# An orders change in the first of 16 attention heads, and new interleaving orders for the other 15

### What does this kernel compute?

```python
x = x + gnn(layernorm(x), edge_index, W, b)         # x [1250, 1024], 40000 edges
y = layernorm(x)[None]
q, k = rope(einsum('bsd,hdp->bhsp', y, Wq)), rope(einsum(..., Wk))   # 16 heads, P = 64
gv, go = gate(y, Wsel_v), gate(y, Wsel_o)           # sigmoid, the best 2 of 8 experts kept
v = einsum('bsd,bhse,hedp->bhsp', y, gv, Wv)
att = softmax(einsum('bhsp,bhtp->bhst', q, k) / 8)
o = einsum('bhst,bhtp->bhsp', att, v)
src2 = einsum('bhsp,bhse,hepd->bsd', o, go, Wo)
src = ln(y + src2); src = ln(src + relu(src @ W1 + b1) @ W2 + b2)
x = x + src
```

### What was edited?

The first head gets three lists of its own, for TensorE, VectorE and ScalarE. Its lists name two more steps: `choose` (the last four pieces of the gate choice, which stood ahead of the head, now inside it on VectorE) and `gates` (transposes of the gates on TensorE, their copy out of PSUM on VectorE, and the copy to DRAM and back on ScalarE). The transposed gates go through PSUM banks 0 and 1 and the first head's values through banks 7 and 6, where before both were different. The first projection waits for the weight chunks one by one. ScalarE scales four chunks, not two, ahead of the last high half of the front, and does the last exponential behind all chunks. The 15 later heads get new lists, of the same steps in another order. GpSimd waits once for all its padding writes.

```diff
         def tensor_order():
...
-                ("project", 0, 0), ("values", 0, 0), ("project", 0, 1), ("values", 0, 1), ("project", 0, 2), ("turn", 0, 0),
-                ("values", 0, 2), ("project", 0, 3), ("values", 0, 3), ("project", 0, 4), ("project", 0, 5), ("turn", 0, 1),
-                ("values", 0, 4), ("turn", 0, 2), ("project", 0, 6), ("turn", 0, 3), ("project", 0, 7), ("output", 3, 0),
...
+                ("project", 0, 0), ("values", 0, 0), ("project", 0, 1), ("project", 0, 2), ("values", 0, 1),
+                ("values", 0, 2), ("turn", 0, 0), ("turn", 0, 1), ("project", 0, 3), ("values", 0, 3), ("project", 0, 4),
+                ("turn", 0, 2), ("project", 0, 5), ("turn", 0, 3), ("project", 0, 6), ("project", 0, 7), ("values", 0, 4),
+                ("turn", 0, 4), ("turn", 0, 5), ("project", 0, 8), ("project", 0, 9), ("values", 0, 5), ("turn", 0, 6),
...
+        def first_tensor_order():
+
+            return [
+                ("project", 0, 0), ("project", 0, 1), ("values", 0, 0), ("project", 0, 2), ("project", 0, 3),
+                ("project", 0, 4), ("values", 0, 1), ("project", 0, 5), ("turn", 0, 0), ("turn", 0, 1), ("project", 0, 6),
+                ("gates", 0, 0), ("project", 0, 7), ("gates", 0, 1), ("project", 0, 8), ("turn", 0, 2), ("turn", 0, 3),
+                ("values", 0, 2), ("turn", 0, 4), ("values", 0, 3), ("turn", 0, 5), ("project", 0, 9), ("turn", 0, 6),
+                ("turn", 0, 7), ("values", 0, 4), ("turn", 0, 8), ("turn", 0, 9), ("rough", 0, 0), ("values", 0, 5),
+                ("rough", 0, 1), ("turn maxima", 0, 0), ("scores", 0, 0), ("rough", 0, 2), ("scores", 0, 1),
+                ("values", 0, 6), ("scores", 0, 2), ("rough", 0, 3), ("scores", 0, 3), ("values", 0, 7),
+                ("turn maxima", 1, 0), ("scores", 0, 4), ("scores", 1, 0), ("rough", 0, 4), ("values", 0, 8),
+                ("scores", 1, 1), ("rough", 0, 5), ("scores", 1, 2), ("values", 0, 9), ("turn maxima", 2, 0),
...
+        def first_vector_order():
+
+            return [
+                ("choose", 0, 0), ("project", 0, 0), ("low", 0, 0), ("project", 0, 1), ("choose", 0, 1), ("choose", 0, 2),
+                ("choose", 0, 3), ("low", 0, 1), ("values", 0, 0), ("project", 0, 2), ("project", 0, 3), ("low", 0, 2),
+                ("low", 0, 3), ("project", 0, 4), ("turn", 0, 0), ("low", 0, 4), ("low values", 0, 0), ("turn", 0, 1),
+                ("gates", 0, 0), ("project", 0, 5), ("project", 0, 6), ("turn", 0, 2), ("low", 0, 5), ("values", 0, 1),
+                ("low", 0, 6), ("turn", 0, 3), ("project", 0, 7), ("values", 0, 2), ("project", 0, 8), ("low", 0, 7),
+                ("turn", 0, 4), ("low values", 0, 1), ("turn", 0, 5), ("gates", 0, 1), ("low values", 0, 2), ("low", 0, 8),
+                ("project", 0, 9), ("turn", 0, 6), ("turn", 0, 7), ("low", 0, 9), ("values", 0, 3), ("turn", 0, 8),
...
+        def first_scalar_order():
+
+            return [
+                ("project", 0, 0), ("high", 0, 0), ("project", 0, 1), ("split", 0, 8), ("project", 0, 2), ("high", 0, 1),
+                ("project", 0, 3), ("high", 0, 2), ("high", 0, 3), ("project", 0, 4), ("project", 0, 5), ("turn", 0, 0),
+                ("high", 0, 4), ("turn", 0, 1), ("project", 0, 6), ("values", 0, 0), ("high", 0, 5), ("turn", 0, 2),
+                ("project", 0, 7), ("high", 0, 6), ("turn", 0, 3), ("high", 0, 7), ("turn", 0, 4), ("project", 0, 8),
+                ("values", 0, 1), ("values", 0, 2), ("turn", 0, 5), ("turn", 0, 6), ("turn", 0, 7), ("high", 0, 8),
+                ("project", 0, 9), ("high", 0, 9), ("values", 0, 3), ("turn", 0, 8), ("turn", 0, 9), ("split", 0, 9),
+                ("gates", 0, 0), ("turn maxima", 0, 0), ("weights", 0, 0), ("weights", 0, 1), ("weights", 0, 2),
+                ("values", 0, 4), ("weights", 0, 3), ("values", 0, 5), ("split", 0, 10), ("turn maxima", 1, 0),
+                ("weights", 0, 4), ("weights", 1, 0), ("values", 0, 6), ("values", 0, 7), ("weights", 1, 1),
+                ("values", 0, 8), ("weights", 1, 2), ("split", 0, 11), ("turn maxima", 2, 0), ("weights", 1, 3),
...
-        def values_bank(i):
-            return i % 2 if i < LATE_VALUES else 6 + i % 2
+        def values_bank(h, i):
+            return 7 - i % 2 if h == 0 else i % 2 if i < LATE_VALUES else 6 + i % 2
 
...
             return ap.rearrange("p a b -> p (a b)")
...
                 pool.memset(buf[:, :, T:PITCH], 0.0).then_inc(att_pads, 1)
...
             pool.memset(kb[P:P + 1, :, 0:T], SM).then_inc(att_pads, 1)
+            pool.wait_ge(att_pads, 10)
 
...
             for par in range(2):
...
                 choose_best(t - 1)
...
                     low_of_turned(t, NT, 4)
-            choose_second(NT - 2)
-            sigmoid(NT - 1)
-            choose_best(NT - 1)
-            choose_second(NT - 1)
-
             def take_goT(tiles):
...
                 return dve.tensor_copy(goT[:, first:first + n, :],
-                                       ps[:, 6 + first // 4 % 2, 0:n * T].rearrange("p (a b) -> p a b", a=n))
+                                       ps[:, first // 4 % 2, 0:n * T].rearrange("p (a b) -> p a b", a=n))
 
...
             dve.sem_inc(og_pair_ready, 2 * CH)
...
                     if h or i >= 2:
...
                     gate = gv[:, i:i + 1, ds(EX * h, EX)].rearrange("p o e -> p (o e)").unsqueeze(2)
-                    chain.step(dve.tensor_tensor(vprod[:, :, :], ps[0:T, values_bank(i), :].rearrange("p (e c) -> p e c", e=EX),
+                    chain.step(dve.tensor_tensor(vprod[:, :, :], ps[0:T, values_bank(h, i), :].rearrange("p (e c) -> p e c", e=EX),
                                                  gate.to_broadcast([T, EX, P]), ALU.mult))
...
                         .then_inc(v32_ready, 1)
...
                         dve.tensor_tensor(og_lo[:, j % 2, :, a, 0:T], og32[:, :, a * T:(a + 1) * T],
...
 
-                chain.enter(h, NT * 2 + NT * 2 + NCK * 3)
-                for what, j, n in vector_order():
+                if h:
+                    chain.enter(h - 1, NT * 2 + NT * 2 + NCK * 3)
+                for what, j, n in vector_order() if h else first_vector_order():
                     if what == "project":
...
                     if what == "low":
...
                         normalise(j)
...
                         gated(j)
-                    if what == "output" and (h or j < 3):
+                    if what == "output":
                         add_out(j, n)
-                    if what == "output" and h == 0 and (j, n) == (3, 0):
+                    if what == "choose":
+                        (choose_second, sigmoid, choose_best, choose_second)[n](NT - 1 if n else NT - 2)
+                    if what == "gates" and n == 0:
                         for par in range(2):
...
                             take_goT(tiles).then_inc(goT_ready, 1)
-                    if what == "output" and h == 0 and (j, n) == (3, 1):
+                    if what == "gates" and n == 1:
                         take_goT(range(8, NT)).then_inc(goT_ready, 1)
-                chain.leave(0)
-            chain.n += H * (NT * 2 + NT * 2 + NCK * 3)
+                if h:
+                    chain.leave(0)
+            chain.n += (H - 1) * (NT * 2 + NT * 2 + NCK * 3)
 
...
             dve.tensor_scalar(b1c[:, :], b1c[:, :], SQ, None, ALU.mult).then_inc(b1_ready, 1)
...
                 statistics(t)
...
                 if t == NT - 1:
-                    scale_chunk(0)
-                    scale_chunk(1)
+                    for c in range(4):
+                        scale_chunk(c)
                 high_of_turned(t, NT, 4)
-            scale_chunk(2)
-            scale_chunk(3)
-            exponential(NT - 1)
             for c in range(4, KD):
                 scale_chunk(c)
+            exponential(NT - 1)
 
...
                 def load_gates(j):
...
                     if j + 2 < NCK:
...
 
-                for what, j, n in scalar_order():
+                for what, j, n in scalar_order() if h else first_scalar_order():
                     if what == "project":
...
                     if what == "high":
...
                         high_values(n)
...
                         take_qkT(n)
+                    if what == "gates":
+                        act.wait_ge(goT_ready, 3)
+                        act.dma_start(goT_dram, flat(goT[:, :, :])).then_inc(goT_out, 16)
+
+                        act.wait_ge(goT_out, 16)
+                        load_gates(0)
+                        load_gates(1)
                     if what == "turn maxima":
-                        if h == 0 and j == 0:
-                            act.wait_ge(goT_ready, 3)
-                            act.dma_start(goT_dram, flat(goT[:, :, :])).then_inc(goT_out, 16)
-
-                            act.wait_ge(goT_out, 16)
-                            load_gates(0)
-                            load_gates(1)
                         take_maxima(j)
...
```

(113 more changed lines are left out.)

15 lines of the change are left out of this document (14 added, 1 removed).

### What did one profiled run look like?

How to read it: one execution, slowest core, us unless ns; L and a number is a source line. 1 busy time by engine, 2 the same in 40 slices (tenths; PEclk the granted TensorE clock), 3 DMA queues, 4 the chain that set the end, 5 groups by cost and what they waited for, 6 DMA issues and landing times.

```text
span 2956.7 us, 53718 instructions
## 1 busy us (share of the span) xinstructions
PE 2812.9 (95%) x20209; PEld 1607.7 (54%) x20209; DVE 1974.3 (67%) x4509; ACT 1331.7 (45%) x2609; POOL 411.6 (14%) x286
## 2 busy tenths in 40 slices
PE   4888978999999999999999999999999999999998
PEld 2444545555555555555555555555555555555544
DVE  7886785757575757575757575757575757575775
ACT  3433443535353535353535353535353535353454
POOL 1001021111010101010101010101010102020340
PEclk9999988999999999999999999999999999999999
DMA  4231235302020203030303030303030303030344
GB/s 133 83 83 54 85 101 101 81 20 81 20 81 19 82 17 83 16 85 15 86 15 86 15 86 15 86 15 86 15 86 15 86 14 87 13 88 12 96 102 114
DMA packets 94387, 181.66 MB, mean 61 GB/s; under 512 B 8451, under 2 KB 56119, under 8 KB 94013
## 3 DMA queue, kind: packets, MB, share of 16 engines
q1 hardware_dynamic: 46300, 121.19, 13.8%
q10 hardware_dynamic: 43664, 41.61, 5.8%
q0 software_dynamic: 4176, 15.49, 2.7%
HBM read 160.98 MB, written 22.40 MB: 62 GB/s over the span
## 4 chain that ended last, share of the span: by engine, by line
PE 76%; DVE 16%; issue 3%; ACT 2%; DVEq 2%; DMA 0%; POOL 0%; ACTq 0%; POOLq 0%
PE ps L1841 25%; PE ps L1808 25%; PE ps L1824 7%; PE ps L1907 4%; PE ps L1872 2%; DVE pT L1161 2%; PE ps L1891 2%; PE ps L1892 2%; DVE h_hi L907 2%; PE ps L1718 2%; PE ps L1988 2%; DVE h_lo L909 2%; DVE mx L1154 1%; PE ps L1966 1%; DVE og L1187 1%
## 5 line engine op out<-in xcount | busy, mean ns | idle before, releaser
L1841 PE MATMUL ps<-wqkv_hi,xT_hi 128*128 128x512 f16 x1280 | 486.1, 380 | 3.2 <-DVE v L1131 3.2
L1808 PE MATMUL ps<-wo_hi,og_hi 128*128 128x512 f16 x1280 | 485.8, 380 | 3.0 <-DVE arena L1167 1.9
L1841 PE MATMUL ps<-wqkv_lo,xT_hi 128*128 128x512 f16 x1280 | 485.6, 379 | 0.0
L1841 PE MATMUL ps<-wqkv_hi,xT_lo 128*128 128x512 f16 x1280 | 485.5, 379 | 0.0
L1808 PE MATMUL ps<-wo_lo,og_hi 128*128 128x512 f16 x1280 | 485.4, 379 | 0.0
L1808 PE MATMUL ps<-wo_hi,og_lo 128*128 128x512 f16 x1280 | 485.3, 379 | 0.0
L1483 ACT ACTIVATE p<-ps,consts 125x500 f32<-125x500 f32 x400 | 269.0, 672 | 259.4 <-PE ps L1892 158.8
L1161 DVE TENSOR_TENSOR pT<-p,pT 125x500 f16<-125x500 f32 x400 | 299.5, 764 | 79.0 <-ACT pT L1485 79.0
L756 POOL TENSOR_TENSOR wo_lo<-stage,wo_hi 128x1024 f16<-128x1024 f32 x64 | 150.3, 2348 | 1329.2 <-ACT stage L1518 1329.2
L1167 DVE SCALAR_TENSOR_TENSOR arena<-ps,arena 125x512 f32<-125x512 f32 x312 | 214.3, 687 | 99.0 <-PE ps L1808 98.9
L1485 ACT ACTIVATE pT<-ps,consts 125x500 f16<-125x500 f32 x400 | 270.1, 675 | 0.0
(11 more groups left out here) (271 smaller groups left out, 4903.5 us busy)
## 6 DMA issues: line engine op xcount, KB each, us to landing
go_b<-goT_dram ACTq DMA_DIRECT2D x160, 250.0 KB, 4.2
stage<-wqkv SPq DMA_DIRECT2D x120, 320.0 KB, 2.9
stage<-wo SPq DMA_DIRECT2D x64, 512.0 KB, 3.9
xb<-x SPq DMA_DIRECT2D x20, 448.0 KB
a_dram<-h_hi SPq DMA_DIRECT2D x10, 560.0 KB
h_lo<-a_dram SPq DMA_DIRECT2D x10, 560.0 KB
x_dram<-xb SPq DMA_DIRECT2D x10, 500.0 KB
x_dram<-rowvecs POOLq DMA_DIRECT2D x10, 500.0 KB, 18.0
```

The lines of the kernel that those rows point to most:

```text
L1808: last = pe.matmul(ps[:, 6 + half, :], o_part_[:, j % 2, k, a, :], w_part[:, k, half * HALF:(half + 1) * HALF], start=(k == 0 and o_part_ ...
L1841: last = pe.matmul(ps[:, values_bank(i), :], x_part[:, k, i, :], w_part[:, k, 2 * P:WQKV], start=(k == 0 and x_part is xT_hi and w_part is ...
```

### What were the times without the change?

| what | value |
|---|---|
| time of the profiled execution | 2958.47 us |
| its span in the profile | 2956.7 us |
| busy: PE, DVE, ACT, POOL | 95%, 67%, 45%, 14% |
| granted clock, mean of the span | 0.987 |
| granted clock, 480 to 500 us | 0.57 |
| PE busy, 480 to 500 us | 12.70 us |
| ACT, exponential of the last tile, then weight chunks 4 to 7 | from 420.43 us |
| POOL, low halves of weight chunks 4 to 7 | 422.07 to 427.9 us |
| DVE, choice of gates | 426.6 to 435.8 us for the last tile |

### What did the forecast say?

The prediction took TensorE to set the pace in every head. Gains of 13 us (first head), 5 us (its start) and 3 us (later heads) sum to 21 us off, giving 2939 us, range 2927 to 2951 us.

### Faster or slower?

Run time went down by 0.63%.

The kernel after takes 2941.48 us (median of 4 runs, 2939.79 to 2943.07), against 2960.01 us for the kernel before in the same runs: a ratio of 0.9937 with an interval of 0.9924 to 0.9951. It is faster by some 18.5 us. The profiled spans differ by as much: 2956.7 and 2938.0 us.

A forecast was written before the change was run, and what follows sets the result against it.

The forecast's parts named there:

- The mechanism that was forecast: First head, 478 to 505 us: values 5 to 9 fill TensorE's VectorE gaps between row maxima and scores, at half clock.
- the first head's term: First head: 146.7 us against 127.5 us at the inner pace; 13 of the 19 us counted as gain.
- the other reason given: First head: VectorE still has some 20 us of gate choice to fit in, so not all 19 us counted.
- The start: Ahead of the first head: TensorE's 7.8 us wait for the last low half of the weights shrinks; 5 us gain.
- the hidden first projection: Start of the first head: projection follows the splits chunk by chunk, so its 2.7 us is mostly hidden.
- the earlier last split: Ahead of the first head: exponential stands behind the chunks, so the last split comes about 3.5 us earlier.
- The later heads: 15 later heads: new orders have little to win, about 1 us a head idle; 0.2 us each, 3 us in sum.
- The way to the other side: 15 later heads: new order adds about 1.5 us wait each, 22 us, leaving 2962 us; slower overall given 0.04.

### Why was the prediction right, and where its terms were wrong?

**The forecast.** A time of 2939 us was forecast, from 2927 to 2951; 2941.5 us was measured, 18.5 us below the kernel before. The sum was 13 us for the first head, 5 us for its start and 3 us for the later heads. The direction and the total held, the total in part by luck: the first head gave 6 us less than forecast and the later heads some 4 us more, so two misses largely cancelled.

**The main cause.** The gain is TensorE's time at the start of and in the first head, 11.0 of the 18.7 us between the two profiled spans. The head starts 4.3 us earlier (423.62 for 427.95 us), since TensorE no longer waits 7.8 us for the last half of the weights. It is 6.7 us shorter (139.86 for 146.56 us). Of these, 5.8 us lie ahead of the first row-maxima product: for the same work TensorE idles 3.1 us less there, and it is busy 2.7 us less, as its granted clock is 1.00 and not 0.94. With the old lists in the first head alone the head took 146.55 us again and the kernel 2946.5 us, so its new lists are needed for this; which of their moves gives it is not shown.

**The mechanism that was forecast** for the first head, values products placed between the row maxima so that TensorE has work while VectorE reduces, is real, but the kernel as measured got little of it. From the first row-maxima product on, the head is only 0.9 us shorter for the same work. Once ScalarE's wait for the copy of the gates was moved, this part took 89.6 us at a granted clock of 1.00, against 98.4 us for the same work with the old lists, at 0.91: 8.8 us.

**The step that failed: the first head's term, 13 us for 6.7 measured.** It took off 6 us in a lump, for VectorE's choice of gates and the trip of the gates to DRAM, and sized the trip too small. The new list issues the copy at 467 us and not at 480, while ten transfers of 500 KB issued by GpSimd are still running; these also start 2.9 us later than before (440.1 for 437.3 us). In the kernel before they had nearly ended (DMA share 0.10 between 470 and 480 us) and the copy landed in 3.1 us; in the kernel after the share was 0.87 and it landed in 10.7 us. The Trainium skill, page DMA: Bandwidth & Descriptors, section Issuing engines are not separate DMA queues, says that transfers of the scalar, sync and gpsimd engines end up on the same 16 DMA engines and interleave. The trace agrees: with the ten transfers moved out of the way, the same copy landed in 3.4 us. ScalarE stood idle for 12.4 us, 2.7 us of it spent on issuing the reads back, and TensorE for 5.9 us, where that wait had been 0.5 us.

With ScalarE's wait moved behind its fifth exponential step the kernel took 2933.0 us and the first head 132.8 us, 13.7 us less than in the kernel before, close to the 13 us that the term had forecast. With the ten transfers moved behind the first head's splits the kernel took 2934.6 us and the first head 135.8 us. So the wait for the copy cost the first head 7.0 us, and 4.0 us of it came back when only the collision was taken away. VectorE's choice of gates, the other reason given, cost nothing that shows with the new lists: from the start of the head to its first row-maxima product TensorE idles 0.9 us. In the head of 132.8 us 5.7 us of waits are left, of which 2.4 us are on the exponentials and 1.9 us on the turn of the maxima.

**The start, 5 us for 4.3 measured.** Counted from the last unchanged step of the front it is 4.9 us, so the forecast of the hidden first projection and the earlier last split held. The logits came 3.3 us later (418.77 for 415.44 us), as forecast. With the entry alone put back the kernel took 2945.5 us, 4.0 us more; by the trace the entry is worth 5.1 us at the start and 2.1 us in the head. The part in the head was not foreseen, and it is the clock. After an idle time of 7.7 us the first 48 matmuls ran at a granted clock of 0.50, the level of 1.2 GHz, and took 5.30 us; with TensorE working on the logits right up to them they ran at 1.00, the level of 2.4 GHz, and took 2.72 us. The Trainium skill, page TensorE: Matmul & The Clock Gate, section Wait — 56ns, not 53.3ns?, gives 106.7 and 55.6 ns from start to start for 128 columns; the trace agrees closely, with 110 and 57 ns per matmul.

**The later heads, 3 us for some 7 measured.** Between the two traces they give 7.6 us: 5.0 us over 14 heads, whose period went from 148.22 to 147.79 us in most, and 2.6 us in the last head with the tail. With the old lists for these 15 heads alone the kernel took 2948.3 us and the period was 148.22 us; by that trace the lists are worth 6.5 us, by the medians 6.8 us. The term was underrated since it was read from the waits that the profile names. These grew, from 13.4 to 18.7 us over 900 to 2600 us; the gain lies in time that counts as busy. Between the third head's start and the last's, TensorE was busy for 1907.6 us before and 1901.1 us after, with the same work. Which of the switches between kinds of product became shorter, and which engine's list does it, was not tried.

**The way to the other side**, a wait of 1.5 us added to each later head, came in part: the wait on the normalised outputs grew from 0.3 to 1.1 us in each head. It was more than paid back within the same head.

### What carries over to other kernels?

Before a transfer that an engine waits for is moved earlier, look at what the DMA engines do at its new time; the same copy took 3 us in a quiet stretch and 11 us beside bulk transfers of another engine. Splitting the issue of the copy from the wait for it, with work between, took 7.0 us off the first head, and moving the bulk transfers took off 4.0 us. Where TensorE would wait for another engine, independent products of its own fill the gap. A gap costs twice here, once as idle time and once by the clock: behind 7.7 us of idle time 48 matmuls took 2.6 us more.

And before two traces are subtracted, look at a step that the change does not touch: here it moved by up to 3.9 us from trace to trace, nearly as much as the earlier start is worth.

### What did the runs show of the hardware that was not expected?

A copy of 625 KB from SBUF to DRAM landed after 3.1 and 3.4 us without ten bulk transfers beside it, and after 10.7 and 10.9 us beside them; a weight chunk of 512 KB after 4.7 or 9.0 us. The ten transfers moved into the next head slowed the reads of the gates there (four of 250 KB, median 23.3 us to land) but did not lengthen it (147.95 us).

A rise in named waits went with a fall of the period: 13.4 to 18.7 us over some 11.5 inner heads, and 0.4 us less per head. The start-to-start times of the heads show the gain, the sum of waits does not.
